# Spare TensorE products between the three convolutions of a fused convolution, attention and expert block

**Profiler page.** One profiled execution on the slowest core, in us unless ns is written; L12 is line 12 of the kernel. 1 busy time (PEld: TensorE's weight loads), 2 busy tenths in 40 slices (PEclk: granted clock), 3 DMA queues, 4 the chain that ended last, 5 costly groups with the idle time before them and its releaser, 6 DMA issues.

```text
span 716.6 us, 13723 instructions
## 1 busy us (share of the span) xinstructions
PE 618.5 (86%) x3884; PEld 544.8 (76%) x3884; DVE 455.6 (64%) x1484; ACT 320.1 (45%) x624; POOL 218.3 (30%) x194
## 2 busy tenths in 40 slices
PE   7664699999999965239999999999999999999982
PEld 3642578888788854228999999999999999999972
DVE  2867879999997864515565565565565565565550
ACT  1475678878775522104343334334334334334330
POOL 6040233224655564621221212221131221221220
PEclk9887699999999985559999999999999999999996
DMA  9418878988979841231246383744726628322211
GB/s 252 155 59 293 335 295 308 316 305 296 329 261 369 336 147 52 87 104 31 46 145 203 49 299 47 248 100 95 253 45 169 187 39 289 67 39 46 31 16 15
DMA packets 50197, 121.09 MB, mean 169 GB/s; under 512 B 7308, under 2 KB 38864, under 8 KB 43984
## 3 DMA queue, kind: packets, MB, share of 16 engines
q1 hardware_dynamic: 30368, 98.54, 38.1%
q0 software_dynamic: 11136, 14.00, 11.5%
q10 hardware_dynamic: 8624, 7.68, 4.1%
HBM read 68.09 MB, written 52.11 MB: 168 GB/s over the span
## 4 chain that ended last, share of the span: by engine, by line
PE 65%; DVE 16%; issue 6%; DMA 4%; ACT 3%; SPq 2%; DVEq 0%; another core or an unknown queue 0%; POOL 0%; ACTq 0%; POOLq 0%
PE ps L844 44%; PE ps L871 6%; DMA wset<-in_ew 3%; DVE wset L1116 3%; PE ps L683 2%; PE ps L738 2%; PE ps L693 2%; PE ps L837 2%; DVE stt L1027 1%; DMA img<-in_x 1%; PE ps L768 1%; PE ps L759 1%; PE ps L775 1%; DVE cT L1103 1%; SPq L353 1%
## 5 line engine op out<-in xcount | busy, mean ns | idle before, releaser
L464 POOL DMA_INDIRECT out<-ys,xr x56 | 86.7, 1548 | 309.2 <-DVE ys L1386 235.8
L844 PE MATMUL ps<-wset,hTh 128*128 x896 | 163.0, 283 | 3.5 <-DVE hTl L1354 3.4
L844 PEld LDWEIGHTS ps<-wset,hTh 128*128 128x128 f32 x896 | 141.6, 190 | 10.2 <-issue 5.5
L844 PE MATMUL ps<-wset,xrTh 128*128 x448 | 146.6, 408 | 0.0
L638 ACT ACTIVATE hb<-hb 128x512 f32<-128x512 f32 x112 | 70.4, 633 | 133.5 <-DVE hb L1375 133.2
L844 PE MATMUL ps<-wset,hTl 128*128 x448 | 126.3, 282 | 0.0
L644 ACT CAST hTh<-ps 128x512 fp32r<-128x512 f32 x112 | 60.3, 590 | 99.1 <-PE ps L871 98.6
L1381 DVE TENSOR_TENSOR yb<-ps,bset 128x256 f32<-128x256 f32 x56 | 23.8, 425 | 125.1 <-PE ps L844 125.1
L844 PEld LDWEIGHTS ps<-wset,xrTh 128*128 128x128 f32 x448 | 80.8, 190 | 15.7
L844 PE MATMUL ps<-wset,xrTl 128*128 x224 | 89.1, 398 | 0.0
L1375 DVE TENSOR_TENSOR hb<-ps,bset 128x512 f32<-128x512 f32 x112 | 75.5, 686 | 16.6 <-PE ps L844 16.3
(11 more groups left out here) (196 smaller groups left out, 948.3 us busy)
## 6 DMA issues: line engine op xcount, KB each, us to landing
split_weights<-wset SPq DMA_DIRECT2D x16, 2048.0 KB
wset<-split_weights SPq DMA_DIRECT2D x32, 1024.0 KB
wset<-in_ew SPq DMA_DIRECT2D x16, 1024.0 KB, 10.6
xr<-rows_by_expert ACTq DMA_DIRECT2D x56, 132.5 KB, 2.2
bset<-in_eb SPq DMA_DIRECT2D x8, 640.0 KB
out<-img SPq DMA_DIRECT2D x16, 196.0 KB
img<-in_x SPq DMA_DIRECT2D x6, 392.0 KB, 7.2
rows_by_expert<-padrow SPq DMA_DIRECT2D x9, 132.5 KB
```

The lines of the kernel that those rows point to most:

```text
L464: pool.indirect_dma_start(out, bass.IndirectOffsetOnAxis(xr[:, r % XR, C + E:ROW].bitcast(U32), 0), ys[:, r % YS, :], None, compute_op=ALU ...
L844: last = pe.matmul(dst, rows_k[:, k * 128:(k + 1) * 128], wset[:, bass.ds(column(k) + rest, width)], start=(k == 0 and n == 0), stop=(k == ...
```

**Starting point.**

- median of 3 runs: 713.14 us (710.79 to 713.86)
- profiled execution: 718.35 us, span 716.6 us
- busy: TensorE 618.5 us (86%), VectorE 455.6 us (64%), ScalarE 320.1 us (45%), GpSimd 218.3 us (30%)
- TensorE, products of the first, second and third convolution: to 18.44 us; 24.30 to 41.24 us; 46.82 to 59.40 us
- chain of waits, from 0 to 130 us: second convolution (line 683) 16.95 us, third (line 693) 12.59 us

**Computes.**

```python
# x: (16, 256, 14, 14)
out = relu(_bn(_conv(x, w1, b1, 1, 0)))       # 1x1, 256 -> 64 channels
out = relu(_bn(_conv(out, w2, b2, 1, 1)))     # 3x3, 64 -> 64
out = _bn(_conv(out, w3, b3, 1, 0))           # 1x1, 64 -> 256
x = relu(x + softplus(residual_scale)[0] * out)
t = to_tokens(x)                              # 16 images x 196 tokens x 256
t = t + attention(layernorm(t))               # linear attention, 16 heads
t = t + experts(layernorm(t))                 # top 2 of 8 experts, 256 -> 1024 -> 256
```

**Patch.** TensorE gets a run of products in each of its two stops: 22 after the first convolution and 16 after the second. Each is a float32 product of a full 128 x 128 weight tile with 120 columns of the input image, written to columns 392 to 511 of bank 4, which nothing reads. A run begins once VectorE has taken the statistics of chunk 4, and ScalarE's application of the coefficients to chunk 4 waits until the run has ended. A new semaphore carries that wait; an assertion keeps the count for the second run right.

```diff
+SPARE = 4
+STATS_READ = (5, 30)
...
+        s_spare = sem("spare_products")
...
             def apply(layer, c, out):
 
                 n = (128, MID)[layer]
+                if c == SPARE:
+                    act.wait_ge(s_spare, layer + 1)
                 act.activation(out, ps_chunk(c, n), ACT.Relu, bias=coef[0:n, layer, 1, 0:1],
                                scale=coef[0:n, layer, 0, 0:1]).then_inc(s_ca, 1)
...
+            def spare_products(layer, times):
+
+                pe.wait_ge(s_cst, STATS_READ[layer])
+                for _ in range(times):
+                    last = pe.matmul(ps[:, SPARE, CW:512], w1s[:, 0, :], img[:, 0, 0:512 - CW], start=True, stop=True)
+                last.then_inc(s_spare, 1)
+
             pv = pad[:, :].rearrange("p (b r c) -> p b r c", b=B, c=16)
+            spare_products(0, 22)
             pe.wait_ge(s_wl, 1)
             for c in range(CHUNKS):
                 pe.wait_ge(s_pl, c + 1)
...
+            spare_products(1, 16)
             pe.wait_ge(s_const, NCONST)
             for c in range(CHUNKS):
                 for h in range(2):
...
+            assert done[0] + SPARE + 1 == STATS_READ[1], done[0]
```

**Outcome.** Run time stayed within half a per cent, down by 0.41%.

The changed kernel took 709.38 us (median of 14 runs, 707.62 to 713.15) against 712.06 us before (14 runs, 710.2 to 716.82): ratio 0.9959, 95% interval 0.9943 to 0.9976. By that ratio it is 2.9 us less, with 1.7 to 4.1 us as the interval; the two medians differ by 2.7 us. A second set of runs on another chip gave 0.9958 (0.9928 to 0.9988).

The account below looks back on a forecast made before the run. It took the chain of waits through TensorE's convolutions and its two stops as the bound. Winning 2.4 us in the second convolution and 1.8 us in the third made 4.2 us, giving 709.1 us, range 707.2 to 712.0 us.

Parts of the forecast that it names:

- The outcome given the greatest chance: Whole kernel: faster by over 0.5%, chance 0.56, against 0.38 for within 0.5% and 0.06 for slower.
- The price of the products and the fit: Both stops: about 0.23 us per product; 22 end near 23.4 us, before 24.30; 16 take some 3.6 of 5.58 us.
- The clock over the second stop: Behind the 16 products: 2.0 us idle is less than the 2.4 us after which the clock fell, so it stays full.
- strongest counter-case: Second stop's 2.0 us idle loses the clock, 22 products overrun the first stop, image loop absorbs the rest: about 714.5 us.
- The size of the gain: Second convolution wins 2.4 us (14.5 instead of 16.94), third 1.8 us of 3.6 at half clock: 4.2 us.
- The rest should reach the end: Behind the convolutions: no fixed-time waits, so the gain reaches the end, less a few tenths at the image loop.

**Why the prediction was right, and where a term of its sum was off.**

The main cause is the granted clock. TensorE stood still for 5.9 and 5.6 us between the convolutions; in each stop its clock fell from 2.4 to 1.2 GHz, and it came back only several microseconds into the next convolution. The spare products fill the stops, the clock stays up, and the two convolutions, which are in the chain that sets the end, run at the full clock from their first product: 14.74 instead of 16.94 us and 10.77 instead of 12.58 us. The kernel became 2.9 us faster (1.7 to 4.1). With spare products in the first stop alone, the second convolution took 14.78 us and the third, whose stop was empty, 12.26 us.

For the third convolution the traces leave no room for another cause. In five executions of five kernels (the one before, and four with other runs of spare products) the third convolution spent 3.65, 3.02, 3.41, 5.30 and 3.41 us at the half clock and took 1.81, 1.49, 1.69, 2.63 and 1.70 us more than the 10.77 us at the full clock: half of the time at the half clock, each to within 0.02 us. The second lost 2.2, 2.1 and 1.1 us with 5.7, 5.3 and 2.8 us at the half clock, 0.39 us for each, in proportion too; why not half is not shown. That the gain of the whole kernel is this and nothing else is not shown by the times: a kernel with the first run alone gained 1.8 us (0.2 to 3.4), one with the second alone 2.4 us (0.5 to 4.2), and one that keeps every wait but makes a single product in each stop, so that the clock fell in both, 1.6 us (3.4 less to 0.1 more).

The direction and the mechanism hold; two steps on the way do not, and the forecast time was met partly by luck. It was 709.1 us, and 709.38 was measured. But it was reckoned down from 713.14 us, the median of three runs, and fourteen runs of that kernel gave 712.06; so a start 1.1 us too high made up for most of a gain forecast as 4.0 us, where 2.9 came by the ratio and 2.7 by the medians. The outcome given the greatest chance, a gain of over 0.5%, was not measured either: it is 0.41%, with 0.24 to 0.57% as the interval.

**The price of the products and the fit: right.** The products were costed at about 0.23 us each from four float32 products of 128 columns; 22 took 5.07 us and 16 took 3.73 us, both 0.23 each. They end 0.94 and 2.01 us before the next convolution and delay nothing.

**The clock over the second stop: a step that missed.** The prediction took 2.4 us, the idle time after which the clock fell in the one trace before, as a bound, and argued that a pause of 2.0 us lies under it; that the pause might lose the clock all the same it named as its strongest counter-case. There is no such bound in the traces. The clock fell 4.7 us after the last product in the first stop of the kernel before and 2.4 us in its second; 1.8 us with the second stop empty and the first filled; 5.2 and 3.8 us with one product in each. A pause of 2.0 us behind 16 products held it in the two traces of the kernel as changed and lost it in two others, with no spare products or with 57 in the first stop: the third convolution then took 12.46 and 12.47 us instead of 10.77. How often the changed kernel itself loses it is not known. With 23 products, and a pause of 0.46 us, the clock held in the one trace taken, but the time (ratio 0.9956 against 0.9958 for 16) shows no difference.

The Trainium skill, TensorE: Matmul & The Clock Gate, Part 1 (The HAM clock gate), says of the window in which the chip watches the engine that it is free-running: "it doesn't reset when your kernel starts". By that rule the moment of the fall is a matter of where the stop happens to lie, and the spread from 1.8 to 5.2 us in these traces agrees.

**The size of the gain: a mis-sized term.** The prediction read the loss of an empty stop off one execution: 2.4 us for the second convolution and 1.8 us for the third, 4.2 in all; in that trace the difference is 2.2 and 1.8 us. (The second convolution was reckoned at 14.5 us at the full clock; 36 products in 7.00 us, from which that was worked out, give 14.0, and 14.74 was measured.) Against 14.75 and 10.77 us at the full clock, the three executions in which a stop stayed empty or nearly empty lost 2.2, 2.1 and 1.1 us in the second convolution (16.94, 16.80, 15.86) and 1.8, 1.5 and 2.6 us in the third (12.58, 12.26, 13.40). Their means are 1.8 and 2.0 us, 3.8 in all, an estimate from three draws each. If the third convolution loses its clock in half of the executions, as it did in two of four traces at 1.7 us each, 0.85 us come off and 2.9 are left, which is what was timed; but the interval of 1.7 to 4.1 us holds 3.8 as well, so this accounting is argued and not shown.

**"The rest should reach the end": so for 190 us, and then the clock differs again.** The prediction expected what the convolutions win to reach the end, less a few tenths lost in the loop over the images. In the traces the lead is 4.1 us when that loop starts and still 4.35 us at the last image but one, so no such loss is seen. From there to the first product of the experts the execution before took 6 us longer than the one after, and the clock fell at another moment. Before, it fell to half 0.2 us after TensorE began the output projection of the last image but one, and stayed there for some 3 us; after, it held until 7.6 us behind that start. In the eight traces of all kernels, the stretch took 60.2 to 62.2 us in the four where the clock fell within 0.3 us of that start, 58.2 us in one where it fell 2.1 us behind it, and 56.4 to 56.8 us in the three where it held for over 7 us. It does not go by whether the stops are filled: the kernel with 57 products in the first stop and 16 in the second is among the four, and the one with a single product in each is among the three, with both executions of the kernel as changed. So the end of the loop looks like a second place where the clock is a draw, with more at stake than in the two stops. That the fall makes the difference is read from eight traces and not shown by a run of its own, and that one fall, at half of its length, accounts for under 2 of the 4 to 6 us.

Twelve timed runs of the changed kernel alone spread over 10 us (705.45 to 715.76), so what a few microseconds become there cannot be read from a pair of traces. A kernel whose second convolution was delayed by 6.9 us against the changed one, by 57 products in the first stop, came out only about 4.3 us above it, with intervals of some 2 us either way. Whether part of a shift is taken up there stays open.

**What to carry to other kernels.**

Where a TensorE stage follows a stop on the critical path, look at the granted clock of the stage's first microseconds, not only at the length of the stop: a stage that starts at 0.50 pays for a stop twice. Spare products in a stop gave that back here, ending before the next operand was ready; fill the stop nearly to its end (a pause of 0.46 us cost no more than one of 2.0 us, though it is not shown to hold the clock more often), because one trace's idle time before the fall is a draw and no limit. For the same reason take the loss from several executions before adding it up, and time such a change in many runs when single runs spread over 10 us. And before a difference between two traces is put down to a change, compare the granted clock in the stretches that the change does not touch: here it differed in one of them, with 6 us beside it.

**What the runs showed of the hardware.**

The clock's fall is not tied to a fixed idle time: it came 1.8, 2.4, 3.8, 4.7 and 5.2 us after the last product, and a pause of 2.0 us right after 3.7 us of dense products was enough in two traces of four; in one of these two it fell only when the next convolution had run for 0.5 us. A single spare product of 0.38 us in a stop of over 5 us did not keep it up.
